# Padding a 16-row mask matmul to 128 rows in a block-sparse FFN

## The diff under test

The list, its transpose, the PSUM tile between them and the spread get 128 rows (or columns) instead of 16. The rows behind the sixteenth are zero: two more memsets of VectorE fill the list and the spread at the start of the stage, and the load of the spread waits for them. The list's writer fills only the first 16 columns of each group, and the transpose, the copy and the matmul work on all 128.

```diff
-    spread = sb("spread", [NBLK, F], bf16)
+    spread = sb("spread", [P, F], bf16)
...
-    off = sb("off", [P, NT, NBLK], bf16)
-    off_t = sb("off_t", [NBLK, T], bf16)
+    off = sb("off", [P, NT, P], bf16)
+    off_t = sb("off_t", [P, T], bf16)
...
-    m_ps = pb("m_ps", [NBLK, T], bf16)
+    m_ps = pb("m_ps", [P, T], bf16)
...
-                             (ident_b[:, :], io["ident_b"]), (spread[:, :], io["spread"])):
+                             (ident_b[:, :], io["ident_b"])):
                 act.dma_start(dst, src).then_inc(s["small_in"], 16)
+            act.wait_ge(s["zeros_set"], 5)
+            act.dma_start(spread[0:NBLK, :], io["spread"]).then_inc(s["small_in"], 16)
...
-            for buf in (ties, run_a, run_b):
+            nc.vector.memset(spread[:, :], 0.0).then_inc(s["zeros_set"], 1)
+            for buf in (off, ties, run_a, run_b):
                 nc.vector.memset(buf[:, :, :], 0.0).then_inc(s["zeros_set"], 1)
-            dve.wait_ge(s["zeros_set"], 3)
+            dve.wait_ge(s["zeros_set"], 5)
...
-                nc.vector.tensor_scalar(off[:, :, :], keep_m[:, :, :], -1.0, OFF, ALU.add, ALU.mult)\
+                nc.vector.tensor_scalar(off[:, :, 0:NBLK], keep_m[:, :, :], -1.0, OFF, ALU.add, ALU.mult)\
```

## What the kernel has to compute

```python
prob = softmax(xf @ router_w.T + router_b)            # 16 blocks
_, idx = top_k(prob, 4)
mask = zeros((n, 16), bool).at[arange(n)[:, None], idx].set(True)
h = einsum('nd,ibd->nib', xf, w1b) + b1b              # 16 blocks of 64 hidden units, 256 inputs
h = relu(where(mask[:, :, None], h, 0))
y = einsum('nib,dib->nd', h, w2b) + b2
```

## Where the time went without the edit

| | us |
|---|---|
| time, median of three runs (lowest to highest) | 2268.21 (2264.44 to 2274.67) |
| the profiled execution: its own time | 2267.21 |
| the profiled execution: span | 2265.4 |
| 1790 to 2265 us: TensorE busy / VectorE busy, of 475 us | 457.89 / 380.90 |
| the list matmuls (L1235, 128 of them), busy | 49.3 |
| from one mask list written to the next, 1969.80 to 1999.40 | 29.60 |

### One profiled run, no edit

The page is one execution under the profiler, slowest core; times in us unless marked ns, Lnnn a source line. Parts: engine busy times, 40 slices in busy tenths (PEclk is TensorE's granted clock), DMA queues, the critical chain, the costliest instruction groups (busy, mean ns, idle before and its releaser), DMA issues. The chain is left out here.

```text
span 2265.4 us, 95768 instructions
## 1 busy us (share of the span) xinstructions
PE 2144.2 (95%) x41840; PEld 1038.7 (46%) x41840; DVE 1756.9 (78%) x2180; ACT 1101.1 (49%) x2063; POOL 1160.6 (51%) x1371
## 2 busy tenths in 40 slices
PE   7995999999999999999999999999993599999998
PEld 4562444444444444444444444444442365666665
DVE  5674888888888888888888888888881788888885
ACT  3563555555555555555555555555551344444444
POOL 2333666666666666666666666666660332223331
PEclk9997999999999999999999999999997799999999
DMA  4767121241222312213123131231002333322230
GB/s 153 240 228 155 32 46 32 47 73 32 46 42 42 69 32 46 51 39 62 32 46 59 37 57 32 46 68 31 11 22 72 100 94 91 84 79 83 80 93 33
DMA packets 315942, 153.81 MB, mean 68 GB/s; under 512 B 212624, under 2 KB 292912, under 8 KB 315472
## 3 DMA queue, kind: packets, MB, share of 16 engines
q1 hardware_dynamic: 297680, 131.08, 25.3%
q10 hardware_dynamic: 17920, 17.42, 2.6%
HBM read 95.41 MB, written 53.05 MB: 66 GB/s over the span
## 5 line engine op out<-in xcount | busy, mean ns | idle before, releaser
L743 PE MATMUL s_ps<-e_shift,stat_e 128*32 128x512 f16 x12288 | 849.9, 382 | 2.7 <-POOL stat_e L651 2.7
L711 DVE TENSOR_REDUCE neg_max<-s_ps 128x2 f32<-128x1024 f32 x512 | 627.1, 1225 | 280.5 <-PE s_ps L743 278.8
L647 POOL TENSOR_TENSOR stat_k<-q_rep,mask_b 128x128 f16<-128x128 f16 x1024 | 478.9, 499 | 545.9 <-PE s_ps L743 540.4
L679 ACT ACTIVATE probs<-s_ps,shift 128x512 f32<-128x512 f32 x1024 | 647.4, 684 | 48.6 <-ACT shift L675 1.5
L717 DVE STREAM_TRANSPOSE pt<-probs 128x1024 f32<-128x1024 f32 x513 | 633.4, 1235 | 0.0
L743 PE MATMUL s_ps<-k_rep,stat_k 128*32 128x512 f16 x8192 | 620.6, 379 | 0.0
L743 PEld LDWEIGHTS s_ps<-e_shift,stat_e 128*32 128x32 f16 x12288 | 291.9, 96 | 427.8 <-issue 199.6
L651 POOL TENSOR_TENSOR stat_e<-q_shift,mask_r 128x1024 f16<-128x1024 f16 x256 | 484.9, 1894 | 0.0
L675 ACT ACTIVATE shift<-neg_max 128x2 f32<-128x2 f32 x512 | 104.2, 203 | 648.3 <-DVE neg_max L711 648.3
L771 PE MATMUL o_ps<-pt,vq 32*32 32x256 f32 x16992 | 381.3, 388 | 25.6 <-DVE pt L706 21.5
L743 PEld LDWEIGHTS s_ps<-k_rep,stat_k 128*32 128x32 f16 x8192 | 220.4, 96 | 223.2 <-issue 1.0
(11 more groups left out here) (146 smaller groups left out, 1769.6 us busy)
## 6 DMA issues: line engine op xcount, KB each, us to landing
o_scratch<-o_acc SPq DMA_DIRECT2D x68, 256.0 KB
k_rep<-qk_scratch SPq DMA_DIRECT2D x62, 256.0 KB, 5.2
x_in<-in_x SPq DMA_DIRECT2D x19, 512.0 KB, 6.1
qk_scratch<-qk_lo SPq DMA_DIRECT2D x64, 128.0 KB
v_scratch<-v_sb SPq DMA_DIRECT2D x16, 512.0 KB
vq<-v_scratch SPq DMA_DIRECT2D x64, 128.0 KB, 5.4
pv<-o_scratch SPq DMA_DIRECT2D x32, 256.0 KB
inv<-inv_scratch SPq DMA_DIRECT2D x32, 256.0 KB
```

Source lines behind the costliest of these rows:

```text
L647: last_ = nc.gpsimd.tensor_tensor(stat_k[:, slot, u], q, m, ALU.mult)
L679: nc.scalar.activation(probs[:, pp, u * T:(u + 1) * T], s_ps[:, pp, u], ACT.Exp, bias=shift[:, pp, u:u + 1], scale=SOFT).then_inc(exp_done, 1)
L711: nc.vector.tensor_reduce(neg_max[:, pp], s_ps[:, pp], AX.X, ALU.max, negate=True)\
L743: last_ = nc.tensor.matmul(s_ps[32 * g:32 * g + 32, half, u], stat(g), moving(g), start=start, stop=stop, skip_group_check=True)
```

## A guess before measuring

The prediction took the loop of list, hidden layer, next batch's norm and cast, router and next list to set the batch. Saving 16 x 1.1 = 18 us from 2268 gave 2250 us, range 2240 to 2262, with 0.77 for faster.

## On the chip

About level: a run takes 0.25% less time than it did.

The padded kernel takes 2262.59 us (median of 20 runs, 2259.87 to 2269.11) against 2267.74 us for the kernel before (20 runs beside them): a ratio of 0.9975, with a 95% interval of 0.9966 to 0.9983. It is faster by 5.2 us, not by 18. The profiled execution took 2262.84 us with a span of 2261.0 us; the granted clock was 0.979 over the span.

A forecast was written before the change was run, and what follows sets the result against it.

The forecast's parts named there:

- The gap belongs to the 16-row shape: Hidden layer's list matmul: switching into 16 rows and back costs 0.09 + 0.10 = 0.19 us a tile, which padding removes.
- the rival that the gap belonged to either: Gap due to bf16 operands or ending the accumulation, not rows: nothing moves, 2269 us; no chance of its own given.
- The ReLUs cap the saving: Hidden layer, two alternating PSUM buffers: two tiles need 3.15 to 3.25 us, saving about 1.0 to 1.2 us a batch.
- The padding costs nothing at the start: Start of the stage: extra memsets and the spread's later load lie beside the wait for inverse sums, costing about nothing.
- Starting 1.1 us earlier, it should mostly miss that addition: Next batch's cast, 2.46 us long: starts 1.1 us earlier, mostly misses GpSimd's addition; the loop keeps roughly its shift.
- The second half of the step: Next batch's cast: once started earlier, it should mostly miss GpSimd's addition, into which it had run for 2.46 us.
- The named rival: GpSimd's addition, timed by a load, pins the router, so half the gain remains, 2259 us; no chance of its own given.
- 16 x 1.1 us: Whole kernel: sixteen batches each keep a shift of 1.1 us in the loop, 18 us in all.

## Looking back

### Why the prediction had the saving nearly right and the time wrong

**The main cause.** Padding the list matmul (the seventh of each tile, which adds the mask) did shorten the hidden layer, by 1.34 us a batch. But the next step of the loop, VectorE's cast of the next batch's norm to f16, was already within 0.3 us of a second limit: the last remainder subtraction of the hidden layer (r_lo) on VectorE, held until GpSimd had finished an addition of its own (x2 plus the output bias, x_b). That limit did not move: in the batch read closely, the last r_lo ended 16.77 us after the batch's mask list was written before the change, and 16.76 us after it with the change. So of 5.2 us gained where 18 were forecast, the rest is missing because of x_b: with x_b cut to 4 columns in both kernels the padding was worth 21.4 us, and with x_b moved whole to VectorE in both, 17.0 us (the nearest two runs of these pairs lie 16.5 and 14.7 us apart).

**The gap belongs to the 16-row shape: right.** The forecast was that 0.09 us ahead of the list matmul and 0.10 us behind it would go with the shape. The list matmul now starts 0.22 us behind its predecessor instead of 0.31, and the next full one, where the ReLU does not hold it longer, 0.21 us behind the list matmul (1974.11 to 1974.32) instead of 0.32. The operands are still in bf16 and the list matmul still ends the accumulation, which rules out the rival that the gap belonged to either. The weight load, which had started with its own matmul (both at 1973.49), now runs under the matmul before (1975.40, for a matmul at 1975.62). The Trainium skill (page "TensorEngine Tiling (Array Packing)", section Key Properties) says that changing the tiling mode drains TensorE; the trace agrees in that the list matmul's start and the next one's were both late only while the shapes differed. That 16 rows count as another mode is a reading of the page that no run here shows.

**The ReLUs cap the saving: right in kind, a little too tight.** With two PSUM buffers a tile waits for the second ReLU of the tile two before it. Forecast were 3.15 to 3.25 us for two tiles and 1.0 to 1.2 us saved a batch (by the forecast's own terms, 3.44 less 3.15 to 3.25 us, four times a batch, it is 0.8 to 1.2); the trace shows 3.12 us (1972.80 to 1975.92) and 1.34 us.

**The padding costs nothing at the start: right.** From the first load of the feed-forward stage to its first list it took 53.22 us before (1737.33 to 1790.55) and 53.03 us after (1738.64 to 1791.67).

**"Starting 1.1 us earlier, it should mostly miss that addition": wrong, and this is the step that failed.** The cast of the next batch was to start 1.1 us earlier and to miss x_bo, GpSimd's other addition. It started 0.28 to 0.38 us earlier (16.69 to 16.79 us after the list instead of 17.07), as the loop had been read with one predecessor for the cast, ScalarE's norm, when it has two. The second stood in the trace of the kernel before: its last two r_lo took 2.69 us for what takes about 1.3 us elsewhere, and ended at 1986.57, only 0.3 us before the cast began. With the last r_lo where it was, an earlier norm could gain the cast 0.3 to 0.4 us, whatever the layer saved. So the cast still ran into x_bo in five of twelve middle batches (2.8 us; seven before, 2.5 to 2.9 us), and in the other five before it had already escaped it (0.69 us), which the one batch read for the forecast did not show. The second half of the step was sound: with x_b cut to 4 columns in the padded kernel the cast did start 1.35 us earlier than in the kernel before, and took 0.69 us in all twelve.

**The change also fed the hold.** GpSimd's x_b gets through only when VectorE pauses in its row of r_lo: even cut to 4 columns, it ended 0.08 us behind the row. With the faster layer a seventh r_lo was ready in time, so the row lasted 4.29 us instead of 3.69; x_b ended 2.21 us behind the row in both kernels, and so 0.6 us later after the list (16.21 us instead of 15.62). Now only the eighth r_lo was left to wait for it, instead of the last two; the later x_b and the missing r_lo cancel, which is why the end stood still at 16.76 us. The Trainium skill (page "SBUF — State Buffer", section Who interferes with whom) says that a VectorE instruction with two SBUF inputs contends with a GpSimd instruction that reads SBUF, and that this contention is an exclusive lock. The trace agrees: the last r_lo took 2.38 us beside the full x_b and 0.69 us with x_b cut.

**The named rival pointed at the wrong addition.** It was x_bo, which waits for a load, that was to pin the router and keep half of the gain. What it took back from the padding is small: from a batch's cast to its list it took 12.72 us before and 12.85 us after (the mean of the twelve middle batches of each profile), 0.13 us more. Nor does x_bo pin the router: with x_b cut in the padded kernel the cast came another 1.0 us earlier, and it was still 12.7 us from there to the list. It is a large cost of both kernels (10.75 us from cast to list without either addition), but not the reason why the change moved so little.

**The sum.** From the first list to the end of the span the profiles show 474.85 us before and 469.33 us after, 5.5 us less. Fifteen list-to-list loops went from 29.59 to 29.34 us on average, 3.8 us together. The other 1.7 us come from the last batch (31.02 to 29.30 us after its list), which has no router behind it and so kept its whole saving. The forecast had 16 x 1.1 us.

### What to carry to other kernels

A step with two predecessors gains no more than the distance to the second one, as long as that one does not move: look for it by the time it ends, not by the wait that the profile names, which is that of the later one alone. Here a VectorE instruction of more than three times its usual length (2.38 against 0.69 us) marked a hold by GpSimd; before a saving upstream is counted, see whether the held instruction moves with it. The lone matmul with 16 rows among full ones cost its switches (0.19 us a tile), and zero rows removed them at no cost of their own: with 512 columns it was busy for 0.38 us with 16 rows and with 128.

### What the runs showed that was not expected

A row of back-to-back subtractions on VectorE kept GpSimd out as a whole, not one instruction at a time. With x_b cut to 4 columns in the padded kernel, it began 0.26 us behind the start of seven r_lo, spanned 4.12 us and ended 0.08 us behind the last of them (1975.28 against 1975.20). In the 16-row kernel with the same cut the row had six r_lo and x_b spanned 3.52 us; with x_bo cut as well the row had five and x_b spanned 2.91 us; both ended 0.07 to 0.08 us behind their row. An addition of the same size with no such row beside it (x_bo, cut to 4 columns) took 0.21 us. The profile's spans on GpSimd are rough, but this end follows the row each time. So GpSimd's work was put off to the first pause and then held whatever VectorE needed next. Moving x_b whole to VectorE took the padded kernel from 2262.59 to 2246.62 us, although VectorE is the busier engine of the two (386.59 against 145.45 us from 1790 us on).
